# A branch prefetch hint at the top of every loop body of a two-layer graph network on one core

## The chip, the core and the metric

The kernel runs on one NeuronCore of a Trainium2 chip, in a single launch. The metric is the device time of that launch in microseconds; the lower, the better. Between versions the inputs and the outputs are the same.

## What is computed

A graph of 50000 nodes (16 channels each) and 850000 edges goes through two pre-normalised residual layers. `src`, `dst`, `edge_attr` and the like are inputs; weights are small.

```python
h = relu(layernorm(x))
x = x + L0(h)              # msg[e] = W[type[e]] @ h[src[e]], blocks of 8 nodes, summed by dst
h = relu(layernorm(x))
x = x + L1(h)
# L1, twice over all edges (round 1 and round 2):
w   = relu(edge_attr @ w1 + b1) @ w2 + b2        # 48 -> 48 -> 320 numbers per edge
msg = products of node rows [dst] with w         # 320 products per edge, reduced to 20 or 16
out = segment_mean(msg, src)                     # by source node
out = batch_norm(out)
```

## The kernel before

Edges are laid out in 832 groups of 1024 (8 tiles of 128 edges). Each of the five engines has one hand-written program, and the programs meet only at semaphores; no loop closes with a barrier between engines. A loop is a `Fori` on a single engine: a register counts the passes, and a compare-and-branch at the end of the body jumps back to its top (the back edge). The program has 35 such loops: PE 7, DVE 7, ACT 9, POOL 5, SP 7.

The stages, in order of time:

1. Preparation: 16 pieces of edge numbers are turned into tables (DVE loop closing on line 1577), and the first layer's message table is made.
2. The first layer: gather, sum by node (DVE loop on line 1755, POOL on 783, PE on 1007).
3. Round 1 of the second layer, function `edges()` on each engine. A pass is 8 groups (`EPT = 8`), and there are 104 passes. PE makes the edge weights (line 1052), DVE multiplies them with the node rows (line 1783) and reduces (line 1792), POOL scatters the message rows to HBM, 64 indirect DMAs of 128 rows in a pass (line 795). This stage has two loops on PE, ACT, DVE and SP. Passes before 40 do that work alone (DVE's loop closes on line 1884). From pass 40 on (`EBODY`) each group also sums one half group of rows that is complete already (functions `half_vectors`, `half_rest`, `half_join`, `half_add`); that body is longer, and DVE's loop over it closes on line 1891. POOL has one loop for both, which closes on line 830.
4. `sums()`: the rest of the rows are summed by node (DVE loop on line 1936).
5. Batch norm, and round 2, function `back()`: POOL gathers node rows (line 702), PE makes weights (line 1152), DVE multiplies and reduces (lines 1964 and 1973). DVE's loop closes on line 2055.
6. Batch norm, the residual, and the store.

The names that the prediction uses on DVE: line 1774 (`build_G`) is the first vector instruction of each of the eight groups of a pass in round 1, and so the first after the back edge; line 1792 (`reduce_`) is the last of a group. Line 1833 (`half_join`) belongs to the longer body alone. "issue", as the waits name it, is idle time of an engine for which the profile shows no semaphore that ended it: the engine's sequencer had not got there.

```python
with dve.Fori(EBODY + 1, BODIES - 1) as it:      # line 1891
    body(it, False, False, True)
```

Of the kernel before, what the change touches and what calls it, by code (L numbers as in the profile page):

```python
# [17 lines left out]
GPT = 4  # L39
# [27 lines left out]
def build(nc, N, NG, x, src_cols, dst_cols, typ_cols, vec_cols, dst_row, attr, attr_rows, turn_no,  # L67
# [45 lines left out]
    with ExitStack() as ctx:  # L113
# [89 lines left out]
        block = ctx.enter_context(nc.Block())  # L203

        def k16(t):
# [278 lines left out]
        def _(sp):  # L485
# [50 lines left out]
            load_store(0, False)  # L536
            with sp.Fori(1, PIECES // 2 - 1) as h:
                load_store(h * 2, False)
# [25 lines left out]
            with sp.If(sp.value_load(any_wide[0:1, 0:1], min_val=0, max_val=1) > 0):  # L564
                with sp.Fori(0, turns) as it:
                    inputs0(it, True)
                sp.wait_ge(l0_done, 1)
                for r in range(REPL):
                    sp.dma_start(y_st[r].rearrange("p (q c) -> p q c", c=L0), by_row(acc0[r][0:NP0, :], 1)).then_inc(y_in, 16)
            with sp.Else():  # L570
                with sp.Fori(0, turns) as it:
                    inputs0(it, False)
# [12 lines left out]
            def feed():  # L585
# [31 lines left out]
                for u in range(2):  # L617
                    turn(0, u)
                with sp.Fori(1, EBODY) as it:
                    for u in range(2):  # L620
                        turn(it, u)
# [4 lines left out]
                for u in range(2):  # L626
# [5 lines left out]
                    halves(EBODY, u)  # L632
                with sp.Fori(EBODY + 1, BODIES) as it:
                    for u in range(2):
                        turn(it, u)
                        halves(it, u)
# [10 lines left out]
            def feed_back():  # L647
                R = RB
                turns = sp.value_load(sum_turns[0:1, 0:1], min_val=TURNS - 2, max_val=STURNS - 2) + 2

                def turn(it, first=False):
                    for s in range(GPT):
                        g = it * GPT + s
                        if not first:
                            sp.wait_ge(R.vec_terms, g - (GPT - 1))
                            sp.wait_ge(R.hot, g - (GPT - 1))
                            sp.wait_ge(R.blocks, g - (GPT - 1))
                            sp.wait_ge(R.turned, g - (GPT - 1))
# [5 lines left out]
                with sp.Fori(1, turns) as it:  # L664
                    turn(it)

            def feed_sum():
                R = R_SUM
                turns = sp.value_load(sum_turns[0:1, 1:2], min_val=TURNS - 2 - ETURNS, max_val=STURNS - 2 - ETURNS) + 2

                def turn(it, first=False):
                    for s in range(GPT):
                        g = it * GPT + s
                        if not first:
                            sp.wait_ge(R.summed, g - (GPT - 1))
                        for h in range(2):
# [4 lines left out]
                with sp.Fori(1, turns) as it:  # L681
                    turn(it)
# [16 lines left out]
        def _(pool):  # L699
# [69 lines left out]
            with pool.If(pool.value_load(any_wide[0:1, 0:1], min_val=0, max_val=1) > 0):  # L769
                for g in range(2):  # L770
                    fetch0_waits(g, g, 0)
                    for t in range(TPG):
                        fetch0(g, t)
                pool.sem_inc(R.out_free, GPT - 1)
                body0(0, False)
                with pool.Fori(1, last_turn) as it:
                    body0(it, False)
                body0(last_turn, True)
                for r in range(REPL):
                    pool.wait_ge(R.summed[r], 16 * (TPG // REPL) * GPT * (last_turn + 1))  # L780
                pool.sem_inc(l0_done, 1)
            with pool.Else():
                with pool.Fori(0, last_turn + 1) as it:
                    body0_window(it)
# [13 lines left out]
            def edges():  # L798
# [30 lines left out]
                body(0, False)  # L829
                with pool.Fori(1, BODIES - 1) as it:  # L830
                    body(it, False)
# [4 lines left out]
            def sums():  # L836
# [45 lines left out]
                body(0, True)  # L882
                with pool.Fori(1, last_turn + 1) as it:
                    body(it, False)
# [4 lines left out]
            def back():  # L889
# [18 lines left out]
                body(0, True)  # L908
                with pool.Fori(1, turns) as it:
                    body(it, False)  # L910
# [13 lines left out]
        def _(pe):  # L924
# [31 lines left out]
            count_bins(0)  # L956
            with pe.Fori(1, PIECES - 1) as q:
# [43 lines left out]
            with pe.If(pe.value_load(any_wide[0:1, 0:1], min_val=0, max_val=1) > 0):  # L1001
                join0(0)
                with pe.Fori(1, turns) as it:
                    join0(it)
            with pe.Else():
                sum0_window(0)
                with pe.Fori(1, turns) as it:
                    sum0_window(it)

            def edges():  # L1010
# [83 lines left out]
                body(0, True, False)  # L1094
                with pe.Fori(1, EBODY) as it:
                    body(it, False, False)
                body(EBODY, False, False, True)
                with pe.Fori(EBODY + 1, BODIES - 1) as it:
                    body(it, False, False, True)
# [3 lines left out]
            def sums():  # L1103
# [20 lines left out]
                body(0, True)  # L1124
                with pe.Fori(1, turns) as it:
                    body(it, False)

            def back():
# [57 lines left out]
                body(0, True, False)  # L1186
                with pe.Fori(1, last_turn) as it:
                    body(it, False, False)
# [19 lines left out]
        def _(act):  # L1208
# [25 lines left out]
            for k in range(ZFIRST):  # L1234
                z_copies(k)
                z_leave(k)
            with act.Fori(0, PIECES) as q:
                act.wait_ge(pc_sq, q + 1)
# [38 lines left out]
            with act.If(act.value_load(any_wide[0:1, 0:1], min_val=0, max_val=1) > 0):  # L1277
                with act.Fori(0, cleared) as it:
                    out_copies(it, True, True)
                with act.Fori(cleared, last_turn + 1) as it:  # L1280
                    out_copies(it, True, False)
            with act.Else():
                with act.Fori(0, cleared) as it:
                    out_copies(it, False, True)
            with act.Fori(cleared * GPT, NB) as b:
                clear_bin(b)
# [4 lines left out]
            def edges():  # L1291
# [76 lines left out]
                body(0, True, False)  # L1368
                with act.Fori(1, EBODY) as it:
# [3 lines left out]
                with act.Fori(EBODY + 1, BODIES - 1) as it:  # L1373
                    body(it, False, False, True)
                body(BODIES - 1, False, True, True)

            def sums():
# [21 lines left out]
                body(0, True)  # L1399
                with act.Fori(1, last_turn + 1) as it:  # L1400
                    body(it, False)

            def back():
# [42 lines left out]
                body(0, True, False)  # L1446
                with act.Fori(1, last_turn) as it:
                    body(it, False, False)
# [10 lines left out]
        def _(dve):  # L1459
# [116 lines left out]
            make_piece(1, 1, 0)  # L1576
            with dve.Fori(1, PIECES // 2) as h:
                for u in range(2):
                    make_piece(h * 2 + u, u, h)
# [165 lines left out]
            with dve.If(dve.value_load(any_wide[0:1, 0:1], min_val=0, max_val=1) > 0):  # L1745
                with dve.Fori(0, turns) as it:
                    layer0_wide(it)
# [5 lines left out]
            with dve.Else():  # L1753
                layer0_window(0, True)
                with dve.Fori(1, turns) as it:
                    layer0_window(it, False)
# [11 lines left out]
            def edges():  # L1768
# [138 lines left out]
            def sums():  # L1907
# [27 lines left out]
                body(0, True)  # L1935
                with dve.Fori(1, last_turn + 1) as it:
                    body(it, False)
# [4 lines left out]
            def back(into):  # L1942
# [284 lines left out]
```

## Time and profile before

| what | us |
|---|---|
| median of three runs | 21550.15 |
| lowest and highest of the three | 21499.69, 21556.71 |
| span of the profiled execution, first to last instruction | 21426.9 |

For the profiled execution no time is on record beside its span. The span is 123.25 us under the median of the runs and 72.8 us under the lowest, and what lies around the instructions (start and end of the launch) is in that difference.

The page gives the busy time of each engine over the whole span; its stages have different limits, so they are read apart: the stretch from 1866 to 4890 us is the first loop of round 1, 5152 to 10477 us the loop with the longer body, 10620 to 12580 us the sums, and 12830 to 21290 us round 2.

### The profile page before, as it was taken

The numbers are of one execution on the slowest core, as the hardware profiler recorded it, in microseconds if no ns is written. First come the engines' busy times: TensorE is split into PE (matmuls) and PEld (weight loads), VectorE is DVE, ScalarE is ACT, GpSimd is POOL, SyncE is SP. The second block draws the span as 40 slices with busy tenths as digits, with TensorE's granted clock in tenths as the row PEclk, the third lists the DMA queues.
The fourth block names the chain that finished last, engine by engine and source line by source line (L and its number), as shares of the span: only waits on it lengthen the run. The fifth ranks groups of instructions, "written<-read, shape, count | busy, mean of one in ns | idle before, by whom it ended". The sixth has DMA issues, their size and how long they took to land. (4 is left out here: it accounts for less than half of the span.)

```text
span 21426.9 us, 431318 instructions
## 1 busy us (share of the span) xinstructions
PE 14864.9 (69%) x100949; PEld 8460.1 (39%) x100949; DVE 18726.9 (87%) x34632; ACT 11891.7 (55%) x25942; POOL 15260.3 (71%) x17363
## 2 busy tenths in 40 slices
PE   6555777777777777777666647777777777777775
PEld 2553333333443444444466633333333333333332
DVE  8338888889999989999888889999999999999999
ACT  1003444447888888888899954444444444444443
POOL 0775777777777777777777757777777777777776
PEclk6777888788888888888766667777777777777777
DMA  5223333333333333333222222222222222222222
GB/s 169 73 70 109 104 104 106 106 104 101 102 106 102 101 102 107 101 101 103 83 32 32 32 37 42 42 41 42 41 42 42 42 42 42 42 41 42 41 42 38
DMA packets 1980248, 1527.91 MB, mean 71 GB/s; under 512 B 1365171, under 2 KB 1761203, under 8 KB 1924053
## 3 DMA queue, kind: packets, MB, share of 16 engines
q1 hardware_dynamic: 1496774, 1074.38, 17.9%
q0 software_dynamic: 461632, 418.91, 9.4%
q10 hardware_dynamic: 21456, 31.22, 0.4%
q14 instruction: 356, 2.92, 0.0%
q8 instruction: 30, 0.49, 0.0%
HBM read 1174.25 MB, written 348.96 MB: 71 GB/s over the span
## 5 line engine op out<-in xcount | busy, mean ns | idle before, releaser
L795 POOL DMA_INDIRECT rows_d<-arena x6656 | 6514.1, 979 | 2478.3 <-issue 1922.4
L702 POOL DMA_INDIRECT arena<-s_tab,arena x6848 | 6489.7, 948 | 2241.2 <-issue 1826.6
L1052 PE MATMUL wide<-w,arena 64*128 64x320 f32 x13312 | 2862.0, 538 | 1709.7 <-DVE arena L1783 1698.3
L1152 PE MATMUL wide<-w,arena 64*128 64x320 f32 x13696 | 3579.0, 631 | 412.1 <-DVE arena L1964 354.7
L1417 ACT ACTIVATE arena<-duo,b 128x512 f32<-128x512 f32 x856 | 588.1, 687 | 4703.1 <-PE duo L1143 4691.7
L1964 DVE TENSOR_TENSOR arena<-wide,arena 128x640 f32<-128x640 f32 x3424 | 2811.3, 821 | 378.7 <-PE wide L1152 229.6
L1792 DVE TENSOR_REDUCE arena<-arena 128x40 f32<-128x640 f32 x3328 | 2691.2, 809 | 219.0 <-DMA rows_d<-arena 218.9
L1973 DVE TENSOR_REDUCE arena<-arena 128x32 f32<-128x640 f32 x3424 | 2770.9, 809 | 0.0
L1783 DVE TENSOR_TENSOR arena<-wide,arena 128x640 f32<-128x640 f32 x3328 | 2700.2, 819 | 64.6 <-PE wide L1052 28.3
L1052 PEld LDWEIGHTS wide<-w,arena 64*128 64x128 f32 x13312 | 1235.4, 213 | 2888.5 <-DVE arena L1783 2598.3
L1163 PE MATMUL pair<-arena 128*128 128x192 bf16 x6848 | 847.6, 276 | 2033.3 <-ACT arena L1430 1131.4
L1152 PEld LDWEIGHTS wide<-w,arena 64*128 64x128 f32 x13696 | 1462.8, 249 | 1735.0 <-DVE arena L1964 1372.6
L1423 ACT ACTIVATE arena<-ids,arena 128x128 bf16<-128x128 f16 x6848 | 2082.0, 389 | 0.1
L1305 ACT ACTIVATE arena<-bins,arena 128x98 bf16<-128x98 f32 x6656 | 1864.0, 362 | 0.0
L1163 PEld LDWEIGHTS pair<-arena 128*128 128x128 bf16 x6848 | 608.5, 107 | 2496.5 <-issue 1544.8
L1996 DVE TENSOR_TENSOR arena<-arena,pair 128x1536 bf16<-128x1536 bf16 x856 | 1491.7, 1743 | 0.0
L1918 DVE TENSOR_SCALAR T<-ids,arena 128x512 bf16<-128x512 f16 x3300 | 1241.6, 441 | 283.0 <-DMA arena<-rows_d 277.0
L1143 PE MATMUL duo<-arena,w 128*128 128x512 f32 x1712 | 1382.2, 899 | 0.7 <-ACT arena L1411 0.7
L1031 PE MATMUL duo<-arena,w 128*128 128x512 f32 x1664 | 1362.0, 912 | 0.0
L1386 ACT ACTIVATE T<-ids,arena 128x512 bf16<-128x512 f16 x1500 | 984.4, 713 | 170.3 <-DMA arena<-rows_d 138.1
L1019 PE MATMUL pair<-T,tri 128*128 128x490 bf16 x1664 | 551.5, 417 | 742.4 <-DVE T L1806 714.9
L1298 ACT ACTIVATE arena<-duo,b 128x512 f32<-128x512 f32 x832 | 566.4, 681 | 851.0 <-PE duo L1031 849.4
(257 smaller groups left out, 26031.3 us busy)
## 6 DMA issues: line engine op xcount, KB each, us to landing
arena<-rows_d SPq DMA_DIRECT2D x1712, 148.0 KB
arena<-in_attr SPq DMA_DIRECT2D x208, 1024.0 KB
T<-rel SPq DMA_DIRECT2D x208, 1024.0 KB
arena<-in_attr_rows SPq DMA_DIRECT2D x208, 768.0 KB
arena<-s_tab,arena POOLq DMA_INDIRECT x6848
rows_d<-arena POOLq DMA_INDIRECT x6656
arena<-rows_d SPq DMA_DIRECT2D x1200, 52.0 KB, 2.3
T<-rows_d SPq DMA_DIRECT2D x512, 52.0 KB
```

The source lines that it names most:

```text
L702: pool.indirect_dma_start(out=dst_, out_offset=None, in_=tab, in_offset=bass.IndirectOffsetOnAxis(ap=idx, axis=0)).then_inc(signal, 16)
L795: pool.indirect_dma_start(out=rows_d, out_offset=bass.IndirectOffsetOnAxis(ap=ui[:, s % GPT, t:t + 1], axis=0), in_=M[:, s % GPT, t, :], i ...
L1052: last = pe.matmul(wide[k % 2][:, j, 0:WN], hT[half, s % 2, k * P:(k + 1) * P], w2_sb[0][half, :], start=True, stop=True)
L1152: last = pe.matmul(wide[k % 2][:, j, 0:WN], bhT[half, s % 2, k * P:(k + 1) * P], w2_sb[1][half, :], start=True, stop=True)
L1163: last = pe.matmul(pair[:, s % 2, h * 12 * NS:(h + 1) * 12 * NS], bhot[:, s % 2, 4 * h + t, :], bspread[:, s % 2, 4 * h + t].rearrange("p ...
L1305: last = act.activation(bin_sq[:, t * NB:(t + 1) * NB], bins98[:, 0:NB], ACT.Square, scale=-1.0, bias=sd[:, s, t:t + 1])
L1423: last = act.activation(bsq[:, t, :], ids512[:, 0:P], ACT.Square, scale=-1.0, bias=brow[:, s, t, POS_AT:POS_AT + 1])
L1783: tt(prod[:, k % 2].rearrange("p t (j i) -> p t j i", i=I), wide[k % 2][:, :, 0:WN].rearrange("p t (j i) -> p t j i", i=I), xg[:, s % GPT, ...
L1792: red(M[:, s % GPT, k:TPG:4, GATE_AT:GATE_AT + J], prod[:, k % 2].rearrange("p t (j i) -> p t j i", i=I), AX, ALU.add).then_inc(R.red, 1)
L1964: tt(bprod[:, k % 2].rearrange("p t (j i) -> p t j i", i=I), wide[k % 2][:, :, 0:WN].rearrange("p t (j i) -> p t j i", i=I), bxg[:, s, 2 * ...
L1973: red(bmsg[:, s % 2, 2 * k:2 * k + 2, 0, :], bprod[:, k % 2].rearrange("p t (j i) -> p t j i", i=I), AX, ALU.add).then_inc(R.red, 1)
L1996: tt(bspread[:, s % 2], bupper[:, s % 2].rearrange("p t q c -> p t (q c)").unsqueeze(2).broadcast_to([P, TPG, 4, 3 * NS]), bblk[:, s % 2]. ...
```

## The change

```diff
+        def loop(eng, first, end):
+            return nc.Fori(first, end, engines=bass.OrderedEngineSet([eng.engine]), hint_back_edge=True)
...
-            with sp.Fori(1, PIECES // 2 - 1) as h:
+            with loop(sp, 1, PIECES // 2 - 1) as h:
...
-                with pool.Fori(1, BODIES - 1) as it:
+                with loop(pool, 1, BODIES - 1) as it:
...
-                with dve.Fori(1, EBODY - 1) as it:
+                with loop(dve, 1, EBODY - 1) as it:
...
-                with dve.Fori(EBODY + 1, BODIES - 1) as it:
+                with loop(dve, EBODY + 1, BODIES - 1) as it:
...
-                with dve.Fori(1, last_turn) as it:
+                with loop(dve, 1, last_turn) as it:
```

On DVE, at the head of the longer body of round 1, this stands before (ISA rows work on registers; `spare` and `T` are the tables of line 1774):

```order
L1891 UNCONDITIONAL_BRANCH
L1891 ISA
L230 ISA
L1774 TENSOR_SCALAR arena<-T,spare 128x1024
L1780 ISA
L1782 REGISTER_ALU
L1783 TENSOR_TENSOR arena<-wide,arena 128x640
```

and this in the changed kernel:

```order
L1873 UNCONDITIONAL_BRANCH
L1873 BRANCH_PREFETCH_HINT
L1873 ISA
L212 ISA
L1756 TENSOR_SCALAR arena<-T,spare 128x1024
L1762 ISA
L1764 REGISTER_ALU
L1765 TENSOR_TENSOR arena<-wide,arena 128x640
```

One row came in, as the first of the body; the branch above it is the entry into the loop, and the back edge jumps to the hint itself.

On DVE, at the head of the loop of round 2, this stands before:

```order
L2055 UNCONDITIONAL_BRANCH
L2055 ISA
L1961 REGISTER_ALU
L1963 REGISTER_ALU
L1964 TENSOR_TENSOR arena<-wide,arena 128x640
```

and this in the changed kernel:

```order
L2037 UNCONDITIONAL_BRANCH
L2037 BRANCH_PREFETCH_HINT
L2037 ISA
L1943 REGISTER_ALU
L1945 REGISTER_ALU
L1946 TENSOR_TENSOR arena<-wide,arena 128x640
```

Here too only the hint came in, ahead of the three register instructions that precede the pass's first multiplication.

## Rows read from the trace of the kernel before

**Rows 1.** The page: span, and busy time of each engine over it.
```profile
span 21426.9 us, 431318 instructions
...
PE 14864.9 (69%) x100949; PEld 8460.1 (39%) x100949; DVE 18726.9 (87%) x34632; ACT 11891.7 (55%) x25942; POOL 15260.3 (71%) x17363
```

**Rows 2.** Busy time by stretch (us; count of instructions in brackets), four stages.
```profile
core 0: us, PE busy (x) PEld busy (x) DVE busy (x) ACT busy (x) POOL busy (x), PEclk, DMA share, GB/s
1866.00:4890.00 3024.00, 2165.80 (x15392) 1116.68 (x15392) 2596.53 (x3850) 1367.27 (x4144) 2302.32 (x2369) 0.81 0.30 104
5152.00:10477.00 5325.00, 3869.76 (x33184) 2140.26 (x33184) 4802.44 (x8784) 4431.85 (x9272) 3838.32 (x3904) 0.84 0.33 103
...
12830.00:21290.00 8460.00, 6065.27 (x25306) 2956.35 (x25302) 7984.34 (x15183) 3826.18 (x9278) 6395.61 (x6749) 0.78 0.22 42
```

**Rows 3.** Waits of DVE, 5152 to 10477 us: total, times, longest.
```profile
DVE arena L1774 <- issue: 218.6, 63, 4.1
DVE arena L1774 <- DVE arena L1792: 151.2, 425, 0.4
```

**Rows 4.** Timeline of DVE over a back edge of line 1891: start, duration, instruction.
```profile
5412.59 0.81 DVE L1792 TENSOR_REDUCE arena<-arena 128x40 f32<-128x640 f32 x1
5416.69 0.49 DVE L1774 TENSOR_SCALAR arena<-T,spare 128x1024 bf16<-128x1024 bf16 x1 [3.29 <-issue]
```

**Rows 5.** The same, at the next group of that pass.
```profile
5427.18 0.48 DVE L1774 TENSOR_SCALAR arena<-T,spare 128x1024 bf16<-128x1024 bf16 x1 [0.34 <-DVE arena L1792]
```

**Rows 6.** The same, over a back edge of line 1884 (first loop).
```profile
1946.76 0.49 DVE L1774 TENSOR_SCALAR arena<-T,spare 128x1024 bf16<-128x1024 bf16 x1 [0.83 <-DVE arena L1792]
```

**Rows 7.** Sequencer instructions of three loop lines: count, duration min/median/max in ns.
```profile
L1891 DVEq COMPARE_BRANCH  x62: 55/63/63, 5151.5 to 10477.4; - x62
...
L1884 DVEq COMPARE_BRANCH  x38: 50/56/83, 1864.7 to 4889.2; - x38
...
L2055 DVEq COMPARE_BRANCH  x212: 50/56/80, 12826.9 to 21292.0; - x106
```

**Rows 8.** DMA queues: packets, MB, share; over the span, then 5152 to 10477 us.
```profile
q14 instruction: 356, 2.92, 0.0%
...
q14 instruction: 305, 2.50, 0.2%
```

**Rows 9.** All DMA queues from 1866 to 4890 us, then from 12830 to 21290 us.
```profile
q1 hardware_dynamic: 95894, 225.47, 21.3%
q0 software_dynamic: 75776, 89.87, 9.1%
...
q0 software_dynamic: 215968, 97.19, 11.4%
q1 hardware_dynamic: 242784, 255.62, 11.0%
```

**Rows 10.** Some waits of PE, ACT and POOL, 5152 to 10477 us.
```profile
PE wide L1052 <- DVE arena L1783: 1286.9, 908, 5.8
...
ACT arena L1329 <- issue: 27.7, 30, 1.0
...
POOL rows_d L795 <- issue: 1193.7, 3584, 1.9
POOL rows_d L795 <- DVE arena L1792: 277.0, 267, 4.4
```

**Rows 11.** POOL's scatters: busy, mean ns, idle before; 1866 to 4890, 5152 to 10477 us.
```profile
L795 POOL DMA_INDIRECT rows_d<-arena x2369 | 2303.2, 972 | 722.0 <-issue 627.5 <-DVE arena L1792 94.2 <-ACT arena L1324 0.3
...
L795 POOL DMA_INDIRECT rows_d<-arena x3904 | 3838.3, 983 | 1486.8 <-issue 1193.7 <-DVE arena L1792 277.0 <-ACT arena L1324 16.2
```

**Rows 12.** All waits of DVE that are listed, 12830 to 21290 us.
```profile
DVE arena L1964 <- PE wide L1152: 227.4, 300, 0.9
DVE arena L1964 <- DVE arena L1956: 121.0, 633, 0.2
DVE arena L1951 <- DMA arena<-s_tab,arena: 68.2, 142, 3.6
```

More of the change, by code:

```diff
@@ L564, in _ @@
             with sp.If(sp.value_load(any_wide[0:1, 0:1], min_val=0, max_val=1) > 0):
-                with sp.Fori(0, turns) as it:
+                with loop(sp, 0, turns) as it:
                     inputs0(it, True)
@@ L570, in _ @@
             with sp.Else():
-                with sp.Fori(0, turns) as it:
+                with loop(sp, 0, turns) as it:
                     inputs0(it, False)
@@ L618, in feed @@
                     turn(0, u)
-                with sp.Fori(1, EBODY) as it:
+                with loop(sp, 1, EBODY) as it:
                     for u in range(2):
@@ L632, in feed @@
                     halves(EBODY, u)
-                with sp.Fori(EBODY + 1, BODIES) as it:
+                with loop(sp, EBODY + 1, BODIES) as it:
                     for u in range(2):
@@ L663, in feed_back @@
                 turn(0, True)
-                with sp.Fori(1, turns) as it:
+                with loop(sp, 1, turns) as it:
                     turn(it)
@@ L680, in feed_sum @@
                 turn(0, True)
-                with sp.Fori(1, turns) as it:
+                with loop(sp, 1, turns) as it:
                     turn(it)
@@ L775, in _ @@
                 body0(0, False)
-                with pool.Fori(1, last_turn) as it:
+                with loop(pool, 1, last_turn) as it:
                     body0(it, False)
@@ L782, in _ @@
             with pool.Else():
-                with pool.Fori(0, last_turn + 1) as it:
+                with loop(pool, 0, last_turn + 1) as it:
                     body0_window(it)
@@ L882, in sums @@
                 body(0, True)
-                with pool.Fori(1, last_turn + 1) as it:
+                with loop(pool, 1, last_turn + 1) as it:
                     body(it, False)
@@ L908, in back @@
                 body(0, True)
-                with pool.Fori(1, turns) as it:
+                with loop(pool, 1, turns) as it:
                     body(it, False)
@@ L956, in _ @@
             count_bins(0)
-            with pe.Fori(1, PIECES - 1) as q:
+            with loop(pe, 1, PIECES - 1) as q:
                 for j in range(ZEACH):
@@ L1002, in _ @@
                 join0(0)
-                with pe.Fori(1, turns) as it:
+                with loop(pe, 1, turns) as it:
                     join0(it)
@@ L1006, in _ @@
                 sum0_window(0)
-                with pe.Fori(1, turns) as it:
+                with loop(pe, 1, turns) as it:
                     sum0_window(it)
@@ L1094, in edges @@
                 body(0, True, False)
-                with pe.Fori(1, EBODY) as it:
+                with loop(pe, 1, EBODY) as it:
                     body(it, False, False)
                 body(EBODY, False, False, True)
-                with pe.Fori(EBODY + 1, BODIES - 1) as it:
+                with loop(pe, EBODY + 1, BODIES - 1) as it:
                     body(it, False, False, True)
@@ L1124, in sums @@
                 body(0, True)
-                with pe.Fori(1, turns) as it:
+                with loop(pe, 1, turns) as it:
                     body(it, False)
@@ L1186, in back @@
                 body(0, True, False)
-                with pe.Fori(1, last_turn) as it:
+                with loop(pe, 1, last_turn) as it:
                     body(it, False, False)
@@ L1236, in _ @@
                 z_leave(k)
-            with act.Fori(0, PIECES) as q:
+            with loop(act, 0, PIECES) as q:
                 act.wait_ge(pc_sq, q + 1)
@@ L1277, in _ @@
             with act.If(act.value_load(any_wide[0:1, 0:1], min_val=0, max_val=1) > 0):
[L1278 removed]
+                with loop(act, 0, cleared) as it:
                     out_copies(it, True, True)
[L1280 removed]
+                with loop(act, cleared, last_turn + 1) as it:
                     out_copies(it, True, False)
             with act.Else():
[L1283 removed]
+                with loop(act, 0, cleared) as it:
                     out_copies(it, False, True)
[L1285 removed]
+            with loop(act, cleared * GPT, NB) as b:
                 clear_bin(b)
@@ L1368, in edges @@
                 body(0, True, False)
-                with act.Fori(1, EBODY) as it:
+                with loop(act, 1, EBODY) as it:
                     body(it, False, False)
@@ L1372, in edges @@
                 body(EBODY, False, False, True)
-                with act.Fori(EBODY + 1, BODIES - 1) as it:
+                with loop(act, EBODY + 1, BODIES - 1) as it:
                     body(it, False, False, True)
@@ L1399, in sums @@
                 body(0, True)
-                with act.Fori(1, last_turn + 1) as it:
+                with loop(act, 1, last_turn + 1) as it:
                     body(it, False)
@@ L1446, in back @@
                 body(0, True, False)
-                with act.Fori(1, last_turn) as it:
+                with loop(act, 1, last_turn) as it:
                     body(it, False, False)
@@ L1576, in _ @@
             make_piece(1, 1, 0)
-            with dve.Fori(1, PIECES // 2) as h:
+            with loop(dve, 1, PIECES // 2) as h:
                 for u in range(2):
@@ L1745, in _ @@
             with dve.If(dve.value_load(any_wide[0:1, 0:1], min_val=0, max_val=1) > 0):
-                with dve.Fori(0, turns) as it:
+                with loop(dve, 0, turns) as it:
                     layer0_wide(it)
@@ L1754, in _ @@
                 layer0_window(0, True)
-                with dve.Fori(1, turns) as it:
+                with loop(dve, 1, turns) as it:
                     layer0_window(it, False)
@@ L1935, in sums @@
                 body(0, True)
-                with dve.Fori(1, last_turn + 1) as it:
+                with loop(dve, 1, last_turn + 1) as it:
                     body(it, False)
```

## The prediction

> **What bounds the kernel now.** I read the page first, then stretches by stage, the waits of each engine in each stretch, the timeline around the back edges, and the DMA queues by stretch. On the page DVE is the busiest engine with 87% of the span, and POOL follows with 71% [rows 1]. By stage that is not one limit but several [rows 2]. In the first loop of round 1 (1866 to 4890 us) DVE is busy 2596.53 of 3024 us, and POOL sets the pace: its 2369 scatters take 2303.2 us with 722.0 us idle between them, 722.0 / 2369 = 0.305 us before each one whatever is named as the releaser [rows 11], so it never waits for anything longer than its own issue. In the longer loop (5152 to 10477 us) DVE is busy 4802.44 of 5325 us, which is 61 passes of 5325 / 61 = 87.3 us, and its listed waits are for its own earlier instruction or for "issue" [rows 2, 3]; PE waits for DVE there [rows 10]. So DVE bounds that loop. In round 2 DVE is busy 7984.34 of 8460 us and bounds it too; there its waits are for PE, for itself and for gathers, and no "issue" is among them [rows 2, 12].
>
> **What the back edges cost now.** A hint can give back only what a back edge loses, so that is what to look for. In the longer loop line 1774 waits 218.6 us for "issue" in 63 waits, 3.47 us each [rows 3], and the branch on line 1891 is executed 62 times [rows 7]. The timeline shows that this is the back edge: the last reduce of a pass ends at 5413.40 us and the next pass starts 3.29 us later, while between two groups of the same pass that step costs 0.34 us [rows 4, 5]. DVE's branch itself takes 63 ns [rows 7], so the rest is neither the branch nor a semaphore. It is code being fetched, I conclude: the queue of kind "instruction" moves 305 packets with 2.50 MB in this stretch, 305 / 61 = 5 packets of 8.2 KB in every pass, and these are 305 of the 356 that q14 moves in the whole span [rows 8]. In the first loop and in round 2 no instruction queue appears at all [rows 9]: what these loops run on every engine stays on the chip. DVE's back edge on line 1884 costs 0.83 us [rows 6], and round 2 has no "issue" wait on DVE [rows 12]. In the longer loop ACT and POOL have no "issue" wait over 1.0 and 1.9 us [rows 10], so the five packets belong to DVE. Only one of the 35 loops pays, then, but it does so on the engine that bounds its stage.
>
> **The change part by part.** It does two things.
>
> The hint on line 1891. If it has the block with the loop's top fetched before the branch is reached, that back edge should cost what one on the same engine costs where no block is fetched: 0.83 us [rows 6] in place of 3.47 us [rows 3]. The saving is 2.64 us in each of 62 passes, 163.7 us. This lies on the path, since DVE has no other wait there. There is room for the fetch, as a pass is 87.3 us long and the stall 3.5 us. What is late next is POOL: a pass is 64 scatters, and 64 x (0.983 + 0.305) = 82.4 us is its own pace [rows 11], while DVE's pass becomes 87.3 - 2.64 = 84.7 us. POOL keeps 2.3 us in hand, and so the whole saving shows. PE waits for DVE's results [rows 10] and follows; ACT is busy 4431.85 of the 5325 us [rows 2], 72.7 us of a pass, and follows too.
>
> The hint instruction itself, in every pass of 35 loops. The trace of before has none. The nearest row is another instruction of DVE's sequencer about a branch, the compare-and-branch with 63 ns [rows 7]; at that, 62 passes of the longer loop cost 62 x 0.063 = 3.9 us on the path. Elsewhere I cost it at nothing. The first loop of round 1 has POOL as its bound, and POOL's idle time is 0.305 us before every scatter, the first of a pass like the others. In round 2 DVE waits for PE, itself or DMA, not for its sequencer [rows 12]; if that cover were gone, 212 x 0.063 = 13 us would be added. The bounds of one hint are nothing (its sequencer may run ahead of the engine) and the 2.64 us of a whole fetch, if the sequencer stood still until the block is there. I take 63 ns, since the branch is the row nearest in kind.
>
> The sum is -163.7 + 3.9, about -160 us. The profiled execution's span would go from 21426.9 to 21267 us. The time reported is the median of runs, 21550.15 us, which is 123 us above that span; I carry the difference over and forecast **21390 us**, 0.74% less. A measurement of this kernel can tell about 0.3% from no change, some 65 us.
>
> The saving itself has bounds. Below, the fetch may be hidden in part only. Above, groups of line 1774 that hold the edge could lose more than the gap, since after it the sequencer has not run ahead; if the whole gap of 3.47 us came down to the 0.34 us of a step within a pass [rows 5], it would be 62 x 3.13 = 194 us, and POOL's 82.4 us would still allow it. That gives 21356 us.
>
> **A rule that speaks against it.** Five blocks pass through in each pass and yet the loop's first block is gone when it is wanted [rows 4, 8], while round 2's body stays whole [rows 9]; so what is held is some few blocks, and each new one pushes an older one out. A block that the hint brings in at the top of the pass could be pushed out again by the four that follow. [...] No row here shows whether a hint is acted on when it is read or only near the branch. If on reading, the sum is not -160 but +4 us. This is the first rival.
>
> **The rivals.**
>
> *The hint does nothing for the edge*, because it is ignored, or because the block it brings is pushed out before the branch. For it: the loop's top is the block the chip has just read when the hint is read. Against it: nothing in the trace. Time: 21550 + 4 to 17 us of hints, about 21560 us.
>
> *Every hint starts a fetch, also where the target is held.* Then loops that now fit would move a block in each pass, and one that is needed next could be pushed out. The place that decides is round 2 on DVE: it bounds a stage of 8460 us, has 212 back edges [rows 7] and no fetch now [rows 9]. A stall like that of line 1891 there costs 212 x 2.64 = 560 us, against the 160 us gained: 21550 - 160 + 560 = 21950 us. It turns to a loss from 160 / 212 = 0.75 us a pass. For it: a hint in 34 loops has nothing to give there, and what it does with a held target no row shows. Against it: in round 2 no fetch happens at all although blocks behind the loop are just as near, so a block that is held is evidently not fetched again in sequence.
>
> *Another engine's body moves.* A few more instructions ahead of a loop, and one in it, shift which blocks it touches, and POOL's loop on line 830 is the other long one. If it came to need a block more than is held, it would pay up to 62 x 2.64 us in the longer loop and 38 such [rows 7] in the first, where POOL is the bound: 100 us there. Its own hint should then hide this as it does DVE's. I fold it into the case above.
>
> **How the numbers follow.** The hint hides the fetch: 0.72, at 21390 us, own range 21330 (the 194 us, and 25 us for the spread of the runs) to 21470 us (half the saving). The hint does nothing for the edge: 0.17, at 21560 us. Fetches where there were none, or a hint that stops its sequencer: 0.11, at 21950 us or beyond. Faster by over 0.3% is the first case, within 0.3% the second, slower the third. A range that is to hold 8 in 10 has to reach from 21330 us over the second case's centre, to 21565 us; what is left out is mainly the third.
>
> **What would show it.** Right: the gap before line 1774 after the back edge of line 1891 falls from about 3.3 us to 0.8 to 0.9 us, the "issue" wait of 218.6 us on that line nearly vanishes, the stretch of 61 passes shrinks from 5325 to about 5165 us, and the other stretches keep their lengths within some us. The instruction queue may still move about 305 packets there, since blocks go on passing through; only their timing changes. Wrong: the gap stays at 3.3 us (first rival), or instruction packets appear in round 2 and "issue" appears among DVE's waits there (second).

## The result, and the profile after

| | before, us | with the hints, us |
|---|---|---|
| median of four runs | 21553.43 | 21287.98 |
| lowest and highest | 21499.69, 21612.06 | 21235.89, 21408.23 |
| span of the profiled execution | 21426.9 | 21257.3 |

The ratio is 0.9887, with a 95% interval from 0.9845 to 0.9929. The kernel is faster, and the time lies 42 us under the low end of the range that was forecast. Two later measurements of the same change, with more runs of the kernel before beside them on the same chip, gave 0.9904 (0.9889 to 0.9918) and 0.992 (0.9905 to 0.9934), so the change is worth some 170 to 205 us by these ratios. For the changed kernel the profiled execution's own time is on record: 21259.22 us, 1.9 us more than its span.

The page of the changed kernel, the lines that answer to [rows 1] and [rows 8] (span and busy times; then the two instruction queues: packets, MB, share):

```profile
span 21257.3 us, 433802 instructions
...
PE 14829.2 (70%) x100949; PEld 8440.5 (40%) x100949; DVE 18734.9 (88%) x34632; ACT 11890.3 (56%) x25942; POOL 15247.5 (72%) x17363
...
q8 instruction: 30, 0.49, 0.0%
q14 instruction: 50, 0.41, 0.0%
```

No engine does other work than before. What is gone is instruction traffic: 50 packets on q14 in place of 356. The longer loop of round 1 now runs from 5156 to 10302 us, and these are all the DMA queues and all the waits of DVE in it:

```profile
q1 hardware_dynamic: 415776, 397.87, 25.3%
q0 software_dynamic: 124928, 148.16, 8.8%
q8 instruction: 1, 0.02, 0.0%
```

```profile
DVE arena L1756 <- DVE arena L1774: 221.9, 488, 0.9
DVE T L1815 <- issue: 16.0, 81, 0.3
```

The 305 packets are not only earlier, they do not occur (the one on q8 is at the stretch's edge). The "issue" wait of 218.6 us [rows 3] on the first instruction of a pass (line 1774 before, 1756 now) is not listed any more; its 63 cases now count among the waits for DVE's own last instruction. In the timeline, one back edge of that loop:

```profile
5408.27 0.81 DVE L1774 TENSOR_REDUCE arena<-arena 128x40 f32<-128x640 f32 x1
5409.96 0.49 DVE L1756 TENSOR_SCALAR arena<-T,spare 128x1024 bf16<-128x1024 bf16 x1 [0.88 <-DVE arena L1774]
```

That is 0.88 us where it was 3.29 us [rows 4]; the first loop's back edge had 0.83 us [rows 6]. In the traces the 61 jumps back of this loop have gaps of 3.29 to 4.11 us before, 3.57 us in the mean, and of 0.87 to 0.92 us after, 0.88 us in the mean. Sequencer instructions on the loop lines of the longer loop, the sums and round 2, first of the changed kernel, then the one of the sums before (count, ns min/median/max, first and last start):

```profile
L1873 DVEq BRANCH_PREFETCH_HINT  x62: 39/39/45, 5071.6 to 10218.1; - x62
L1873 DVEq COMPARE_BRANCH  x62: 55/61/79, 5156.2 to 10302.2; - x62
...
L1918 DVEq COMPARE_BRANCH  x149: 55/61/85, 10444.1 to 12381.5; - x149
...
L2037 DVEq COMPARE_BRANCH  x212: 55/61/74, 12629.6 to 21118.0; - x106
```

```profile
L1936 DVEq COMPARE_BRANCH  x149: 50/56/80, 10614.5 to 12578.6; - x149
```

The trace shows what the change put in: 2484 rows BRANCH_PREFETCH_HINT (PE 501, DVE 493, ACT 504, POOL 490, SP 496) are the whole difference between its 433802 and the 431318 instructions before [rows 1], and no other operation has a row more or less. They stand on 29 of the 35 loop lines, on each of them as many as that line has COMPARE_BRANCH rows; the six other loops lie behind the branch on `any_wide` and make no pass with these inputs. In the longer loop DVE's next row after the branch is the hint, in each of the 61 jumps back. Which branch a hint names is not in the rows; which back edge it acts on, e1 and e2 show.

First and last branch give the length of each stage, against [rows 7] and the last row:

| stretch, first to last back edge | before, us | after, us | difference |
|---|---|---|---|
| longer loop of round 1, 61 passes | 5325.9 | 5146.0 | -179.9 |
| sums, 148 passes | 1964.1 | 1937.4 | -26.7 |
| round 2, 211 passes | 8465.1 | 8488.4 | +23.3 |
| all the rest (what remains of the spans) | | | +13.7 |
| span | 21426.9 | 21257.3 | -169.6 |

One more wait of DVE in the longer loop, listed before but not shown in [rows 3], answers to the 16.0 us on line 1815 above:

```profile
DVE T L1833 <- issue: 42.8, 134, 0.6
```

So DVE's listed waits there fall from 218.6 + 151.2 + 42.8 = 412.6 us to 221.9 + 16.0 = 237.9 us, by 174.7 of the 179.9 us.

POOL was named as what is late next. Its waits in the longer loop now:

```profile
POOL rows_d L777 <- issue: 1188.1, 3570, 1.9
POOL rows_d L777 <- DVE arena L1774: 112.3, 264, 1.1
```

It still waits for DVE, 112.3 us in place of 277.0 [rows 10]: DVE's pass is 5146.0 / 61 = 84.4 us, and POOL keeps a little in hand.

### The profile page after: what moved, and what is told of

Read it like the earlier page. It is cut to its first block and busy times, and to the rows that moved or that the text cites. A ratio compares the mean times of both kernels' runs of the same rounds, so it can differ in the third digit from the quotient of the medians.

```text
span 21257.3 us, 433802 instructions
## 1 busy us (share of the span) xinstructions
PE 14829.2 (70%) x100949; PEld 8440.5 (40%) x100949; DVE 18734.9 (88%) x34632; ACT 11890.3 (56%) x25942; POOL 15247.5 (72%) x17363
## 5 line engine op out<-in xcount | busy, mean ns | idle before, releaser
L1399 ACT ACTIVATE arena<-duo,b 128x512 f32<-128x512 f32 x856 | 588.1, 687 | 4722.7 <-PE duo L1125 4693.4
L1304 ACT COPY arena<-arena 128x40 f32<-128x40 f32 x832 | 181.7, 218 | 1501.1 <-DMA rows_d<-arena 1501.1
```

## The experiments

Three questions were open: whether the one back edge is the whole gain, why the packets vanished, and where the sums' 26.7 us and the other 100 us between the medians come from.

**One hint alone (e1), all hints but that one (e2), and the change again (e3).**

```diff
-                with dve.Fori(EBODY + 1, BODIES - 1) as it:
+                with nc.Fori(EBODY + 1, BODIES - 1, engines=bass.OrderedEngineSet([dve.engine]), hint_back_edge=True) as it:
```

> The kernel before with one hint alone, on DVE's loop over the longer body of round 1 (line 1891). Theory A (all of the gain is that one back edge): its gap falls from 3.52 to about 0.87 us, the 61 passes take about 5146 us in place of 5325, the instruction queue is empty there, and the ratio to the kernel before is 0.992 (170 of 21500 us), the same as with all 35 hints. Theory B (the other 34 hints give a part of the 265 us between the medians): the ratio is nearer to 1 than that of the change by up to 0.004. Theory C (the part of the 265 us beyond 170 is the spread of the runs): at an equal granted clock this kernel and the change differ by less than 20 us.

Measured: 21255.73 us against 21451.76 us, ratio 0.9904 (0.989 to 0.9918). DVE's waits from 5155 to 10294 us, and no instruction queue there:

```profile
DVE arena L1774 <- DVE arena L1792: 204.1, 483, 0.9
DVE T L1833 <- issue: 34.3, 160, 0.4
DVE arena L1774 <- issue: 1.7, 5, 0.3
```

For e2 the changed kernel got this line back:

```diff
-                with loop(dve, EBODY + 1, BODIES - 1) as it:
+                with dve.Fori(EBODY + 1, BODIES - 1) as it:
```

> The changed kernel without the hint on line 1891: 34 hints that have no stall to remove. Theory A: ratio 1.000, within 0.001, the gap at line 1891 back at 3.4 to 3.5 us and about 305 packets in that stretch. Theory B: faster by up to 95 us, ratio 0.996. If a hint costs something on the path (39 ns in each of 212 passes of round 2 and the like), slower by at most 15 us, 1.001.

Measured: 21471.46 us against 21451.76 us, ratio 1.0013 (0.9999 to 1.0026). The stall and the packets are back (waits of DVE, then the instruction queue, 5159 to 10502 us):

```profile
DVE arena L1756 <- issue: 225.2, 65, 4.7
```

```profile
q14 instruction: 305, 2.50, 0.2%
```

> The change again, beside the two others on the same chip, for the size of the effect. Theory C: the ratio is 0.992 (0.990 to 0.994), and its runs lie on one line of time against granted clock, some 75 us for each 0.01 of clock, 165 to 180 us under the line of the kernel before. Theory B: the ratio stays at 0.988 while that of the one hint alone is 0.992.

Measured: 21259.5 us against 21451.76 us, ratio 0.9904 (0.9889 to 0.9918), the same as e1. So theory A holds: one of 35 hints carries the gain, and the 34 others together do not move the time by an amount that can be told from nothing. Theory B falls. But that nothing is a sum of two effects, which the branches in the longer loop of e1 and of e2 show together with the table above:

```profile
L1891 DVEq COMPARE_BRANCH  x62: 55/61/90, 5155.0 to 10294.0; - x62
...
L1873 DVEq COMPARE_BRANCH  x62: 55/63/88, 5158.4 to 10502.7; - x62
```

With its one hint e1 takes 5139.0 us there, and the change takes 5146.0 us; e2 takes 5344.3 us, and the kernel before 5325.9 us. So the other hints cost 7.0 and 18.4 us in that loop. A hint thus acted on the back edge of the loop that it stands in: alone on line 1891 it brought that edge to 0.88 us in the mean (e1), and 34 hints on other loops left it at 225.2 / 65 = 3.5 us (e2). In the sums e2 takes 1937.5 us in place of 1964.1 us, a gain of 26.6 us. Both are taken up below.

For theory C, here is the stretch of round 2 in three profiles with the same work (stretch, its length, busy time by engine, granted clock in the third figure from the right): the change's first profile, e3's, and e1's, which has no hint in that stage.

```profile
12632.00:21115.00 8483.00, 6116.80 (x25308) 2977.69 (x25307) 7989.72 (x15181) 3828.15 (x9284) 6395.01 (x6750) 0.77 0.24 42
```

```profile
12632.00:21257.00 8625.00, 6478.43 (x25306) 3123.33 (x25306) 7996.12 (x15178) 3827.06 (x9280) 6388.71 (x6752) 0.73 0.22 41
```

```profile
12650.00:21130.00 8480.00, 6135.39 (x25298) 2983.09 (x25294) 7981.94 (x15175) 3825.13 (x9279) 6389.26 (x6745) 0.77 0.22 42
```

The same program took 142 us more in e3's profile, where the granted clock was 0.73 in place of 0.77; only TensorE is busier, by 362 us in its matmuls (PE) and 146 us in its weight loads (PEld). At the clock of 0.77 the hinted and the unhinted kernel take the same. The traces of all 13 profiles agree, with hints in round 2 or without: from its first to its last back edge it takes 8459 us at a clock of 0.780 (e6), 8488.4 us at 0.770 (the change), 8489.3 us at 0.767 (e1) and 8631 us at 0.725 (e3). So the +23.3 us of round 2 in the table go with the granted clock of this stage, not with the hints.

The runs say the same. The first four of the change took 21235.89 and 21259.22 us at 0.777 and 0.779, 21316.74 us at 0.769, 21408.23 us at 0.757. The 41 runs of the kernel before beside the experiments lay between 21422.48 and 21542.32 us, at clocks from 0.762 to 0.778; a straight line through them falls by 63 us for each 0.01 of clock, and they scatter about it by 11 us. The 15 runs of the change lie 165 us under that line in the mean, the four of e1 168 us, and the twelve of e2 8.5 us above it. So theory C holds: at an equal clock the change and the one hint differ by some 3 us (the ratio of 0.992 expected of e1 lies just above its interval, the 170 us expected are nearly met), and the 265 us between the first medians are 165 us of gain and some 100 us of spread. The first runs of the kernel before, between 21499.69 and 21612.06 us, are the only ones without a clock on record; that it was lower is likely, and not shown.

**Where the body lies, without any hint (e4, e5, e6).** In the trace of the kernel before, a pass of the longer loop has 350 rows of DVE, and three places where it is late, by 0.29 to 0.36 us, are 129 and 128 rows apart (counted out below, behind e6). By that a block is taken to be 128 instructions, and by the packets of the same loop 8.2 KB. That four blocks are held, and that entering one fetches the next, was the author's assumption when e4 to e6 were set up, for them to test. A loop's first instruction was placed with `head_slot`, for e4 at slot 0, for the others at 32 and 40 (a slot is the place of one instruction in a block):

```diff
-                with dve.Fori(EBODY + 1, BODIES - 1) as it:
+                with nc.Fori(EBODY + 1, BODIES - 1, engines=bass.OrderedEngineSet([dve.engine]), head_slot={dve.engine: 0}) as it:
```

> No hint anywhere; the longer body of DVE starts at the first slot of a fetch block, so that its 350 instructions lie in three blocks of 128 in place of four. If four blocks are held, and entering a block fetches the next one, then three and the one behind them stay: no packets in the stretch, gap at the back edge 0.8 us, ratio 0.992 without any hint. If a body over some 256 instructions always loses its top, the gap stays at 3.5 us and the ratio is 1.000.

Measured: 21280.51 us, ratio 0.9911 (0.9896 to 0.9927), and no instruction packet from 5152 to 10286 us. Without a hint, a shift of the code alone gives the gain, and a body of 350 instructions, well over two blocks of 128, keeps its top.

> No hint; DVE's longer body of 350 instructions starts at slot 32 of a fetch block, so that it ends at slot 382, the last of three blocks of 128 being full to 2. Theory D (blocks of 128 instructions, four held, the next one fetched on entering a block): still no packet in the stretch of the 61 passes, gap 0.85 us as from slot 0. If what matters is the size of the body alone, or blocks of another size, the gap is the same here and from slot 40.

> No hint; the same from slot 40, so that the body ends at slot 390 and touches a fourth block with its last six instructions. Theory D: five packets in every pass again, some 305 in the stretch, gap 3 to 3.5 us, 160 to 190 us slower than from slot 32. Otherwise: no difference from slot 32.

Measured, one run each beside a kernel before of 21432.72 us: 21250.19 us from slot 32, 21422.03 us from slot 40. Slot 32, waits of DVE from 5156 to 10300 us:

```profile
DVE arena L1774 <- DVE arena L1792: 201.8, 484, 0.8
DVE T L1833 <- issue: 50.0, 224, 0.4
DVE arena L1774 <- issue: 1.4, 4, 0.3
```

There is no instruction queue among the DMA queues of that stretch. Slot 40, the instruction queue and the first wait, 5152 to 10476 us:

```profile
q14 instruction: 306, 2.51, 0.2%
```

```profile
DVE arena L1774 <- issue: 224.2, 63, 4.3
```

Eight slots decide over 171.84 us between two single runs, at clocks of 0.779 and 0.777. In the loop itself the difference is 5321.8 - 5141.6 = 180.2 us, from the register instruction ahead of each branch (slot 32, then slot 40):

```profile
L1891 DVEq ALU_OP  x62: 40/40/45, 5159.0 to 10300.6; - x62
...
L1891 DVEq ALU_OP  x62: 40/40/45, 5155.1 to 10476.9; - x62
```

The trace has 350 DVE instructions from one back edge to the next: from slot 32 they end at slot 382, inside the third block of 128; from slot 40 at 390, in the fourth.

Where the blocks begin can be seen in the traces, if DVE's instructions are counted from the top of the body and the time at which each starts is compared, in the mean of the passes, with run e4. From slot 32 the 97th is late by 0.10 us, from slot 40 the 89th by 0.37 us; both stand at slot 128. In the kernel before, the 62nd, the 191st and the 319th are late, each by 0.29 to 0.36 us. They are 129 and 128 apart, so the body starts near slot 67 and ends in its fourth block. The five packets of a pass start 1.1, 6.7, 16.4, 50.9 and 78.9 us after the branch in the mean, and those three instructions start at 15.5, 46.9 and 78.2 us: first comes the target, then the block after it, then, behind each entry into a block, one block more. In the longer loop, entering a block takes 0.29 to 0.37 us more where packets move and 0.07 to 0.13 us more where none does. Behind a long vector instruction nothing of it shows: from slot 40 the 217th and the 345th instruction (slots 256 and 384) follow vector instructions of 0.81 and 0.96 us and are not late at all.

Theory D holds for DVE in these runs: a packet of 8.2 KB goes with one block of 128 instructions, and the packets come out as if entering a block fetched the one behind it and four blocks were held. A body that touches three blocks, four with the one behind, keeps its first block and moves no packet (e4, e5); without a hint, one that touches four, five with the one behind, moves five packets in every pass (305 in the kernel before, 306 in e6) and waits 224.2 / 63 = 3.6 us at its top (e6).

This leaves a rival for e1 and the change: the gain could come from the shift that the hint makes, one instruction more in the body, and not from what the hint does. The traces speak against it. In e1 the late instructions are the 61st, 190th and 318th (the hint not counted), by 0.12 to 0.13 us, so the body still reaches its fourth block. In e2, whose body lies 15 instructions further on, they are the 47th and the 175th, and without its own hint it fetches five blocks in every pass.

The same count tells what the other hints cost in the longer loop. In the change and in e2 the entries into the second and third block (46th and 174th instruction, 47th and 175th) fall between two groups, where they show: 0.13 us each in the change, 0.36 to 0.37 us each in e2. In the net of all entries that makes the 7.0 us of the change against e1 and the 18.4 us of e2 against the kernel before. It is the place of DVE's code, and not the time of a hint (39 ns).

**Can a hint bring back a block that is gone? (e7, e8)** The longer body is written out twice in a pass, so that it touches six blocks or more; e8 has the hint, as shown, and e7 has `False` in its place.

```diff
-                with dve.Fori(EBODY + 1, BODIES - 1) as it:
-                    body(it, False, False, True)
+                with nc.Fori(0, (BODIES - EBODY - 2) // 2, engines=bass.OrderedEngineSet([dve.engine]), hint_back_edge=True) as h:
+                    for u in range(2):
+                        body(h * 2 + (EBODY + 1 + u), False, False, True)
```

> No hint; DVE's longer body is written out twice, 31 passes of some 700 instructions (6 or 7 blocks). Theory A: half of the back edges are gone, each with its gap of 3.52 in place of 0.35 us, and the other 31 stay: 31 x 3.2 = 98 us less than before, ratio 0.9955, about 7 packets in each of the 31 passes.

Measured: 21333.89 us, ratio 0.9955 (0.9938 to 0.9972), just as expected, with 7 packets in each of 30 passes. Instruction queue, the wait of the back edge and a wait within the pass, 5236 to 10385 us:

```profile
q14 instruction: 210, 1.72, 0.1%
```

```profile
DVE arena L1774 <- issue: 108.3, 32, 4.3
DVE T L1833 <- issue: 60.0, 173, 0.7
```

> The same with the hint on that loop. Here the loop's first block must be pushed out within a pass, so the hint has to bring it back. If a hint has the block of its branch's target fetched in place of the next one in sequence (theory E): the 31 gaps fall to 0.9 us, about 6 packets a pass, and the time is 15 us under that of the one hint alone, ratio 0.9897. If a hint only keeps the next block from being fetched and cannot bring one back (theory F): gaps stay at 3 to 3.5 us and the ratio is that of two passes without hint, 0.9955.

Measured: 21270.77 us, ratio 0.9926 (0.9909 to 0.9942). The same rows, 5241 to 10317 us:

```profile
q14 instruction: 180, 1.47, 0.1%
```

```profile
DVE T L1833 <- issue: 56.7, 163, 0.7
DVE arena L1774 <- issue: 36.7, 34, 1.3
```

Six packets a pass in place of seven, and 36.7 / 34 = 1.1 us at the edge in place of 108.3 / 32 = 3.4 us: the hint has the target fetched, and the next block in sequence is not fetched in that place. The packets' times show which one it is. In e7 they start 1.1, 6.6, 16.4, 50.8, 78.9, 110.5 and 142.3 us after the branch in the mean. In e8 they start at 2.3, 13.9, 48.4, 76.4, 108.0 and 139.8 us, and the body's first instruction already 0.52 us after the branch: its block was there before the pass's first packet, so it came with the pass before, whose last packet stands where e7 fetches the block behind the loop. Theory E holds, theory F falls. The time was missed: a ratio of 0.9897 was expected, under that of one hint, and 0.9926 came out, over its 0.9904. The edge costs 1.1 and not 0.9 us, and DVE waits longer for "issue" inside the pass (56.7 us on line 1833 against 34.3 us in e1). The hint is not the cause of that, as e7 has 60.0 us there without one: in both traces three instructions of a pass, about 130 apart, are late by 0.30 to 0.35 us, which is what entering a block took above where packets move.

**The sums (e9, e10, e11).**

```diff
-                with sp.Fori(1, turns) as it:
+                with nc.Fori(1, turns, engines=bass.OrderedEngineSet([sp.engine]), hint_back_edge=True) as it:
```

> The kernel before with one hint alone, on SP's loop of the sums (line 681), whose body is fetched nowhere: no instruction packet moves in that stage in any run so far. In the change a pass of that loop took 13.09 us on SP in place of 13.28, and SP's sequencer has no wait there. Theory G (a taken branch with a hint is itself cheaper for the sequencer, by some 180 ns with the instructions behind it, and this shows where the sequencer is the bound): the stage's 149 passes take 1937 us in place of 1964, 27 us less, ratio 0.9988. Theory H (the 27 us came from another engine's hint, or from where the code lies): 1964 us as before, ratio 1.000.

Measured: 21436.65 us against 21447.88 us, ratio 0.9997 (0.9983 to 1.0011), which tells nothing of 27 us; at an equal clock its ten runs lie 14.5 us under the line of the kernel before. The trace tells more: DVE's branches of that stage, and SP's hint and branch.

```profile
L1936 DVEq COMPARE_BRANCH  x149: 50/56/80, 10619.2 to 12556.2; - x149
```

```profile
L681 SPq BRANCH_PREFETCH_HINT  x149: 31/31/65, 10603.7 to 12541.0; - x149
L681 SPq COMPARE_BRANCH  x149: 44/49/80, 10616.7 to 12553.9; - x149
```

The stage takes 12556.2 - 10619.2 = 1937.0 us with SP's hint alone, 1937.4 us in the change, and 1964.1 us before. All six profiles with SP's hint have 1936.6 to 1937.6 us here, and all seven without it 1963.5 to 1964.1 us. Theory G holds: on SP, which issues this stage's loads one after the other, a pass is 0.18 us shorter with the hint, though no instruction packet moves there before either (10620 to 12580 us) and the hint itself takes 31 ns. SP's instructions in the trace show where: from the branch to the next one it takes 269 ns without the hint and 177 ns with it, and a register instruction behind the first load takes 307 and 207 ns; from the tenth instruction of a pass on the two agree within some ns. Why those behind the jump run faster no run shows. That it is only the shift of SP's code was not tried apart; against it speaks that in the change, with the hints of SP's earlier loops ahead of it, a pass is 13.09 us as well.

> Two hints alone, on DVE's line 1891 and on SP's line 681, the two loops whose hint gained anything. If their gains add: 1937 us in the sums and about 5140 us for the 61 passes, ratio 0.990 - 0.0012 = 0.989, some 20 us under one hint alone. Against the change with all 35 hints: equal to 20 us less, since the other 33 cost at most that.

> The change once more, as the yardstick of the run before it on the same chip: ratio 0.990 to 0.991.

Measured: e10 21248.9 us, ratio 0.9915 (0.9901 to 0.993); e11, the change, 21264.3 us, ratio 0.992 (0.9905 to 0.9934). In e10's profile both gains are there together (the 61 passes take 10294.1 - 5155.1 = 5139.0 us, the sums 12369.2 - 10432.6 = 1936.6 us):

```profile
L1891 DVEq COMPARE_BRANCH  x62: 55/61/90, 5155.1 to 10294.1; - x62
```

```profile
L1936 DVEq COMPARE_BRANCH  x149: 50/56/94, 10432.6 to 12369.2; - x149
```

Two hints in place of 35 are as good as all; that they are better by 15 us is within the intervals. In the traces 7.0 us of it are in the longer loop, 5139.0 us with two hints and 5146.0 us with 35, as said above. Both ratios lie above what was expected, 0.989 and 0.990 to 0.991, and that of e10 by more than its interval.

## Why the prediction was right, and where it was wrong

The mechanism was right in all links but one. One loop of 35, of which 29 make passes, pays at its back edge, it is DVE's longer loop, the price is an instruction fetch, and the hint brings the edge down to that of a loop that fetches nothing: 0.88 us, with 0.83 us forecast. POOL did not take over. The wrong link is how the hint helps; it is told with the rivals below. The span was forecast to become 21267 us and became 21257.3 us.

What failed is the step from the span to the time: "I carry the difference over". The 123 us between the profiled span and the median of the runs were taken for what lies around the instructions. In the changed kernel this is 1.9 us, and so it is in each of the 41 runs of the kernel before beside the experiments. The 123 us were spread between executions, and the profiled execution was faster than each of the four timed ones; e3's profile shows how far one program spreads with the granted clock in round 2, 142 us. With that step failed the 25 us allowed for the spread in the range: the four runs of the change alone span 172 us. The saving itself, forecast at 160 us, was 165 us at an equal clock; 21267 us and 1.9 us on top would have been 21269 us. The measured 21287.98 us is 21 us from the forecast span, and 102 us from the forecast time. That the span itself came out within 10 us is in part luck, as terms that were missed offset each other: 19.9 us more in the longer loop and 26.7 us in the sums, against 23.3 us in round 2 and 13.7 us in the rest.

Two terms were missed besides. The saving in the longer loop was put at 163.7 - 3.9 = 160 us and is 179.9 us, 2.95 in place of 2.58 us a pass. The 63 waits of [rows 3] are 61 jumps back, as the last of the 62 branches does not jump, and two short waits; so the gap was 3.57 us in the mean and not 3.47 us, and it fell by 2.69 us, which with 61 jumps is 164 us. The rest is within the pass. "DVE has no other wait there" holds at the edge and not in the loop: the 42.8 us for "issue" on line 1833 became 16.0 us. The entry into the fourth block, 0.36 us late in the kernel before, stands just ahead of that line. The upper bound of 194 us had room for this. The 3.9 us for the hint on the path cannot be seen apart; the hint takes 39 ns there in place of the 63 taken, and DVE's sequencer is a little ahead of the engine at the edge, as in all 61 passes its branch starts 0.32 to 0.33 us before the last reduce ends. And the hints outside that loop, costed at nothing, gained 26.7 us in the sums, where SP's sequencer is the bound (e9: its hint alone gives 27.1 us), which none of the rows read had shown: SP was not looked at in that stage. Against it stand 13.7 us that the spans lost ahead of the first loop, between the stages and behind round 2; their cause was not tried. For the first loop of round 1 the zero held, 4892.7 - 1868.1 = 3024.6 us against 3024.5 us, though the reason given for it does not carry: busy and idle time add up to the stretch for every engine, and do not show that POOL sets the pace.

The wrong link is this. The hint was to bring the loop's first block in early, while as many blocks passed through as before. Of the rivals, the first rested on the fear that a target fetched early is pushed out by the blocks that follow. In the changed kernel nothing is pushed out, because the hint stands in for the fetch that did the pushing: the fifth block is never asked for (no packet in place of 305 here, six a pass in place of seven in e8). The statement that the queue "may still move about 305 packets" was therefore wrong, and the edge came down as forecast for another reason: its target stayed. The second rival, fetches in loops that fit, did not happen: e2 with 34 hints has ratio 1.0013, the change moves no instruction packet from 12630 to 21118 us, and round 2 is as long with hints as without at the same clock (8488.4 us at 0.770 in the change, 8489.3 us at 0.767 in e1). The third, another engine's body moving into one more block, did not happen either, but e5 and e6 show it on DVE: eight slots are worth 172 us. In small it did happen, to DVE's own body, for 7.0 us.

## What to carry to other kernels

Compare a loop's back edge with that of a shorter loop on the same engine, and count the instruction packets per pass. Here the longer loop's edge had 3.57 us in the mean and five packets a pass, on the engine that bounds the stage, and the edge on line 1884 had 0.83 us and none; on the first both a hint (e1, ratio 0.9904) and a shift of the code (e4, 0.9911) paid. The hints ahead of that loop shifted its body by 15 instructions in e2 and cost it 18.4 us, so compare the loops' own lengths before a gain or a loss is put down to what was added. Before a span is turned into a forecast of the time, look at how far the runs spread and at the granted clock of the longest stage (round 2 took 8459 us at 0.780 and 8631 us at 0.725), and don't take the distance between a profile and a median for launch time. On the 29 lines of the change a hint took 31 to 42 ns in the median. The 34 of e2 left the time where it was (ratio 1.0013), though the sums became 26.6 us shorter with them; there SP's own hint gives as much alone (e9, 1937.0 us in place of 1964.1).

## What was not expected of the hardware

The hint does not add a fetch, it replaces one: 305 packets became none in the change, and seven a pass (e7) became six in e8. DVE behaves in e4 to e6 as if four blocks of 8.2 KB were held: 350 instructions from slot 32 run without a packet (e5), while from slot 40 they fetch five blocks a pass and wait 224.2 / 63 = 3.6 us each time (e6). Entering a block while packets move made DVE 0.29 to 0.37 us late (kernel before, e2, e6). A hinted back edge on SP makes a pass of the sums 0.18 us shorter, though nothing is fetched there (e9).
